# One idle product fewer in a ramp, and another order for the last down products of a gated feed-forward layer

**Profiler page.** The page is one execution under the profiler, slowest core; times in us unless marked ns, Lnnn a source line. Parts: engine busy times, 40 slices in busy tenths (PEclk is TensorE's granted clock), DMA queues, the critical chain, the costliest instruction groups (busy, mean ns, idle before and its releaser), DMA issues.

```text
span 205.1 us, 3102 instructions; the slowest of 8 cores (204.1 to 205.1 us)
## 1 busy us (share of the span) xinstructions
PE 179.6 (88%) x961; PEld 130.2 (63%) x961; DVE 130.5 (64%) x347; ACT 129.5 (63%) x291; POOL 126.8 (62%) x144
## 2 busy tenths in 40 slices
PE   0488898789999799999979899989969999999983
PEld 0356777568888456745664475756837888888861
DVE  1539647686656875588891767446678566566562
ACT  3048728999885747789995797830466354554451
POOL 0459974969579745359989498713034956656550
PEclk9999999999999999999999999999999999999999
DMA  5799999810000000000000000000000000000001
GB/s 117 171 263 307 342 312 339 326 44 3 0 2 0 0 0 3 2 2 0 0 3 0 0 0 3 2 0 3 0 0 0 2 3 0 0 0 0 3 0 53
DMA packets 4994, 11.82 MB, mean 58 GB/s; under 512 B 497, under 2 KB 2290, under 8 KB 4850
## 3 DMA queue, kind: packets, MB, share of 16 engines
q1 hardware_dynamic: 4258, 10.07, 16.1%
q0 software_dynamic: 144, 1.18, 1.7%
q10 hardware_dynamic: 576, 0.38, 0.7%
HBM read 11.36 MB, written 0.26 MB: 57 GB/s over the span
## 4 chain that ended last, share of the span: by engine, by line
PE 53%; ACT 17%; DVE 13%; POOL 7%; issue 5%; DMA 2%; ACTq 0%; DVEq 0%; POOLq 0%
PE bank L765 16%; PE bank L777 10%; ACT sc L1239 6%; PE bank L636 4%; POOL h_lo L531 4%; PE bank L958 3%; PE bank L874 2%; DMA ctxr<-in_ctx 2%; PE bank L749 2%; PE bank L905 2%; PE bank L841 2%; PE bank L925 2%; DVE sc L1661 2%; ACT act_t L1126 1%; POOL rs L519 1%
## 5 line engine op out<-in xcount | busy, mean ns | idle before, releaser
L531 POOL TENSOR_TENSOR h_lo<-h,h_hi 128x512 fp32r<-128x512 f32 x38 | 48.6, 1293 | 32.0 <-ACT h_hi L1136 32.0
L508 POOL TENSOR_TENSOR w_lo<-w_raw,w_hi 128x384 fp32r<-128x384 f32 (+1 forms) x40 | 39.5, 1007 | 9.8 <-DVE g L1515 2.9
L1126 ACT ACTIVATE act_t<-bank 128x512 f32<-128x512 f32 (+2 forms) x42 | 23.9, 579 | 25.3 <-PE bank L765 25.2
L1529 DVE TENSOR_TENSOR h<-act_t,bank 128x512 f32<-128x512 f32 x36 | 24.7, 687 | 22.5 <-ACT act_t L1126 22.4
L539 POOL TENSOR_TENSOR sc<-sc,small 128x320 f32<-128x320 f32 x32 | 22.9, 738 | 11.2 <-DVE small L1672 11.2
L1136 ACT CAST h_hi<-h 128x512 fp32r<-128x512 f32 (+2 forms) x42 | 24.7, 595 | 4.2 <-DVE h L1526 2.0
L765 PE MATMUL bank<-xs_hi,w_hi 128*128 128x512 f32 (+1 forms) x68 | 26.9, 395 | 0.0
L765 PE MATMUL bank<-xs_hi,w_lo 128*128 128x512 f32 (+1 forms) x68 | 26.7, 393 | 0.0
L765 PE MATMUL bank<-xs_lo,w_hi 128*128 128x512 f32 (+1 forms) x68 | 26.7, 393 | 0.0
L1540 DVE TENSOR_TENSOR h<-h,bank 128x512 f32<-128x512 f32 x36 | 24.2, 685 | 2.9
L1239 ACT ACTIVATE sc<-sc,small,rqb 128x320 f32<-128x320 f32 x32 | 20.7, 650 | 4.6 <-DVE small L1665 4.6
(11 more groups left out here) (220 smaller groups left out, 343.0 us busy)
## 6 DMA issues: line engine op xcount, KB each, us to landing
w_raw<-in_w SPq DMA_DIRECT2D x7, 576.0 KB, 19.2
w_raw<-in_w SPq DMA_DIRECT2D x8, 384.0 KB, 9.2
sel<-in_sel POOLq DMA_DIRECT2D x1, 1152.0 KB, 11.7
wa_raw<-in_wa SPq DMA_DIRECT2D x2, 384.0 KB, 13.9
w_raw<-in_w SPq DMA_DIRECT2D x1, 573.0 KB, 23.1
x_res<-in_x SPq DMA_DIRECT2D x2, 128.0 KB, 6.0
wA<-in_wA SPq DMA_DIRECT2D x1, 256.0 KB, 4.2
wo<-in_wo SPq DMA_DIRECT2D x1, 256.0 KB, 11.5
```

Source lines behind the costliest of these rows:

```text
L508: return pool.tensor_tensor(lo[:, at:at + width], raw[:, at:at + width], hi[:, at:at + width].bitcast(F32), ALU.subtract)
L531: pool.tensor_tensor(h_lo[0:w, u % HS_BUFS, :], h32[0:w, u % H_BUFS, :], h_hi[0:w, u % HS_BUFS, :].bitcast(F32), ALU.subtract).then_inc(S. ...
L1126: act.activation(act_t[0:w, u % 2, part], a_bank(u)[0:w, part], ACT.Silu).then_inc(S.silu, 1)
L1529: ins_ = dve.tensor_tensor(h, a, b, ALU.mult)
```

**Timings so far.**

| | before |
|---|---|
| median of 3 runs, us | 207.62 (207.47 to 207.80) |
| the profiled execution: time / span of its slowest core, us | 207.21 / 205.1 |
| spans of the 8 cores, us | 204.1 to 205.1 |
| mean granted TensorE clock of the 8 cores | 0.977 to 0.999 |
| busy share of the span: PE / DVE / ACT / POOL | 88% / 64% / 63% / 62% |
| chain that ended last: PE / ACT / DVE / POOL | 53% / 17% / 13% / 7% |
| granted clock from 78 to 86 us, six cores looked at | 1.00 on all |
| granted clock from 196 to 205 us, the same six | 0.85 to 0.99 |

**Computes.**

```python
x = x + tanh(g_xattn[0]) * L0_xattn(layernorm(x), ctx, pad)
x = x + tanh(g_ffn[0])   * L0_ffn(layernorm(x))
x = x + tanh(g_xattn[1]) * L1_xattn(ctx, layernorm(x), keep)   # x gives the latents
x = x + tanh(g_ffn[1])   * L1_ffn(layernorm(x))

# a mixture, for every token t and expert e
h[e, t]  = silu(x[t] @ w1[e]) * (x[t] @ w3[e])
out[t]   = sum_e gate[t, e] * (h[e, t] @ w2[e])

# L1_xattn, per head
q, k, v = latents @ Wq, concat(ctx, latents) @ Wkv
out = softmax(l2norm(q) @ l2norm(k).T * 8 + mask) @ v
```

**Change tried.** Three idle products ahead of the first q transposes become two. In both mixtures the third (low half) down product of each of the last two units is taken out of its unit and issued after the first and second of both.

```diff
-                def down(u):
+                def down(u, parts=(0, 1, 2)):
                     w, at = L.width[u], L.at(u) + 2 * L.width[u]
                     last = u == L.units - 1
-                    pe.wait_ge(S.hi, u + 1 + last)
+                    if 0 in parts:
+                        pe.wait_ge(S.hi, u + 1 + last)
                     if u == 0:
                         pe.wait_ge(S.silu, 3)
-                    for q, (wt, ht) in enumerate(((w_hi, h_hi), (w_lo, h_hi), (w_hi, h_lo))):
+                    for q in parts:
+                        wt, ht = ((w_hi, h_hi), (w_lo, h_hi), (w_hi, h_lo))[q]
                         if q == 2:
                             pe.wait_ge(S.lo, u + 1 + last)
                         mm = pe.matmul(bank[Y_BANK][:, :], wt[0:w, at:at + P], ht[0:w, u % HS_BUFS, :],
                                        start=(u == 0 and q == 0), stop=(u == L.units - 1 and q == 2))
-                    mm.then_inc(S.down, 1)
+                    if 2 in parts:
+                        mm.then_inc(S.down, 1)
...
                         if L is L0 and v >= L.units - 2:
                             c_context(v - L.units + 2)
-                        down(v)
+                        down(v, (0, 1, 2) if v < L.units - 2 else (0, 1))
+                for v in (L.units - 2, L.units - 1):
+                    down(v, (2,))
...
                     if w == ("tq", 0, 0):
-                        keep_clock_up(3)
+                        keep_clock_up(2)
                     c_work(w)
```

**Predicted.** The prediction took the chain of waits through ScalarE's copy, key transposes, scores and exponentials to limit the ramp's gain. It summed 207.62 - 0.31 + 0.23 = 207.54 us and forecast 207.5 us, range 207.1 to 207.95.

**Outcome.** The edit cost 0.51% of the run time.

The changed kernel took 208.75 us (median of 4 runs, 208.53 to 208.83) against 207.68 us for the kernel before on the same chip: 1.07 us slower, ratio 1.0051 with a 95% interval of 1.0033 to 1.0068. The forecast was 207.5 us, the range ended at 207.95. The profiled execution took 208.73 us.

What follows compares the result with a forecast made beforehand.

Steps and rivals of the forecast that it cites:

- The first layer's end: Last low product of the first layer: moved products fit into 0.72 us of TensorE idle before VectorE's h_lo; counted zero.
- The ramp: Latents' attention: one idle product fewer lets transposes start about 0.7 us earlier; ScalarE limits the kept gain to 0.31 us.
- The last layer: Unit 22's low product moves behind the wait for h_hi; four products instead of three follow, adding 0.23 us.
- The rival of a falling clock: Before the last layer's last products: one 1.1 us idle stretch halves the clock, near 208.4 us; slower by over 0.2%: 0.15.

**Why the prediction was wrong.**

**The first layer's end was counted as zero. This is the step that failed.** The prediction said that the products moved there fit into TensorE's idle time ahead of a product that waits for VectorE's h_lo, and that this wait does not depend on them. Both are true: from the start of the layer's last up product (the product that makes the last unit's hidden columns) to that last low product it was 5.65 to 5.68 us before and 5.65 to 5.67 after. But moving them joined TensorE's short pauses into one: 0.29 and 0.74 us became a single 1.29 us on the same core. After it the granted clock fell from 1.00 to 0.50 on four of the eight cores, for about 3.4 us. The idle products that run there, and in whose queue the transposes of the next stage stand, took up to 5.27 us instead of 3.60. From that last low product to those transposes it was 6.56 to 6.64 us on the hit cores and 4.94 to 4.95 on the others and on every core of before. That is 1.6 to 1.7 us on a hit core, the main cause of the measured 1.07 us. The kernel with this reorder alone was 0.84% slower than before by the recorded ratio (209.63 us, the kernel before in the same job 207.81). The whole change with one idle product put into the pause kept the clock at 1.00 there on all cores of the profiled execution and came within 0.11% of before (207.94 us, interval -0.03% to +0.25%).

**The ramp was right in mechanism and a little small in size.** The prediction said that one idle product fewer gives not its own 0.9 us but only what ScalarE can follow, 0.31 us. From the first transposes of the latents to the first scores it was 9.81 to 9.83 us instead of 10.26 to 10.30, 0.45 us less. The mis-sized term took ScalarE's next instruction to start when the activation ahead of it ends; it starts 0.1 us earlier (82.48 us, the one ahead runs from 82.03 to 82.58). The 0.31 us of its sum also lies under the 0.33 us of ScalarE's idle time that it was read from. The transposes came 0.58 us earlier, 1.13 us behind the start of q's copy instead of 1.71, not the 0.7 that was said; that did not bear on the sum. With this part alone the kernel took 207.58 us, 0.19% less than before by the ratio (interval 0.05% to 0.32%).

**The last layer was right in mechanism and stretch.** The low product of the last unit but one used to run while TensorE waited for ScalarE's h_hi; moved behind that wait, it makes four products follow instead of three. Predicted 0.23 us, measured 0.23 (1.65 to 1.67 us from that wait's end to the last transposes, 1.42 to 1.44 before). With this part alone the kernel took 208.22 us against 207.81, 0.17% more by the ratio (interval 0.08% to 0.27%), which is 0.1 us or more above that stretch; the rest was not explained.

**The rival of a falling clock was named, but for the wrong place.** The prediction put it at the end of the last layer, because the windows showed a clock below full from 196 to 205 us. Finer windows show that the clock there fell only after 202 us, behind the last products, where it costs nothing. It also read two pauses of about half of 1.1 us there; before the change there was one of 0.58 us (199.47 us), and the low product filled the time from then on to 200.02. The pause of 1.14 us ahead of the last unit's products left them at full speed on all cores. So it is luck that the time given for this rival, 208.4 us, lies near the measured 208.75. The same reasoning at the first layer's end, where eight passes of idle products and a whole stage follow, would have bounded it: eight passes of 0.43 us at full clock are dearer by up to 3.4 us if all run at half; 1.6 to 1.7 us were measured.

**Why 1.07 and not 1.5 or 1.7 us.** The profiled slowest cores differ by 1.52 us, made up of 1.69 for the clock, -0.45 for the ramp, 0.23 for the last layer and 0.05 at the start. The medians are nearer to each other, since the kernel before took 207.21 us in its profiled execution and 207.68 as a median. The ratios of the three parts alone, multiplied, give 1.0082 (1.7 us) against the measured 1.0051. A core costs time only if it is hit and is also among the last, and which cores were hit differed: 2, 3, 6 and 7 in the profiled execution of the changed kernel, 0, 1, 2 and 5 in that of the first layer's reorder alone, in another job. That this explains the whole difference was not shown.

**What to carry to other kernels.**

Idle time of TensorE is not free room, even where the product behind it waits for another engine: before work is packed ahead of a wait, ask how long the pause becomes and what follows it on TensorE. Where a pause is needed, an idle product can be put into it. Here one that ended before the wait did delayed nothing (the product behind the pause started 5.64 to 5.69 us after the layer's last up product, as without it) and kept the clock in the profiled execution, which is worth 1.6 to 1.7 us on a core that is hit otherwise. Read spans and clock of every core, and windows of 1 us around each pause: one core of the changed kernel with a mean clock of 0.977 was the shortest of the eight (half clock from 17.7 to 24.5 us and behind its last product), one with 0.988 lost 1.7 us at the end of the first layer.

**What the runs showed of the hardware.**

- One pause of 1.28 to 1.34 us, a product, and 0.46 us more were followed by half clock on four of eight cores in each of two profiled executions, and on none of eight where the pause was 0.43 to 0.48 us, nor, in three executions, where it was 0.71 to 0.75 us and a pause of 0.29 to 0.34 us had ended 2.4 us before it did. The same instruction stream on the same chip in the same execution did not get the same clock on every core. Whether the length of the single pause counts or the idle time summed over a stretch was not told apart: filling the pause changes both.
- The half clock did not begin in the pause. On the four hit cores of the changed kernel it began 1.0 to 1.5 us after the start of the product that ended the pause, and lasted 3.4 us. On one core the clock still stood at 1.00 until 72.0 us, 1.4 us after the pause ended at 70.56. TensorE was busy without a break while the clock was at half.
- VectorE's two h_lo halves, 125 or 128 x 256 each, took 2.30 us in the first layer, where GpSimd subtracted weights for 2.15 us beside them (cores 0, 3 and 6 of both kernels: 2.29 to 2.31 us), and 0.91 us in the last, where GpSimd was done. The Trainium skill ("GPSIMD Engine Reference", section "1. Specifications") says that GpSimd shares its SBUF interfaces with VectorE and contends with VectorE's instructions of two SBUF inputs. The trace agrees, with 2.30 against 0.91 us; no run here separated it. The pause of 1.29 us ends when these 2.30 us do.
